# A state-space prelude rearranged: x_proj halves side by side, dt on all partitions, softplus by halves

### What is the reference?

```python
xz = einsum("bld,ed->ble", xn, in_proj_w)          # 256 -> 2 x 512
x_inner, z = split(xz, 2)
xc = silu(causal_conv4(x_inner) + conv_b)          # per channel, 4 taps
x_ssm = einsum("bld,ed->ble", xc, x_proj_w)        # 512 -> 33
dt = softplus(x_ssm[..., -1:] * dt_w + dt_b)       # one dt row, scaled per channel
B, C = x_ssm[..., :16], x_ssm[..., 16:32]
# scan over the sequence, 16 states per channel:
h = exp(dt * A) * h + (dt * xc) * B
y = sum(h * C) + D * xc
out = (y * silu(z)) @ out_proj_w.T + x
```

### What was edited?

- x_proj writes its halves at partitions 0 and 64 of one bank, in place of two banks. Two more products per block, with the dt weights replicated over 128 columns, put the dt row on all partitions directly; the selector product goes.
- The first softplus is made by halves; its linear part moves to VectorE, which also does the corrections, dt and dt·u by halves.
- POOL makes all 64 dbu (before, VectorE made the first), and the diagonals of D and the replicated weights at the start.
- The B rows are broadcast in pieces of 1, 1, 2, 4, 4 and 4, each with its own semaphore and no wait between them; the dt row of the later softplus comes by the same way, as a DMA broadcast.
- The first in_proj block goes through its three kinds of product one after the other, each with its own wait. The second deviation comes ahead of the first xn_high. The order of the C split and the amount of idle TensorE filling change.

```diff
 
 LOGIT_BANK = (ROUTER_BANK, 1)
 IN_ORDER = (0, 1, 2, 4, 3, 5, 6, 7)
-IN_SLOT = (2, 3, 0, 2, 1, 0, 3, 2)
+IN_SLOT = (2, 3, 0, 2, 1, 0, 2, 0)
+DT_BANK, XP_BANK = 6, 2
+B_PIECES = ((0, 1), (1, 2), (2, 4), (4, 8), (8, 12), (12, 16))
 QUARTER = TOK // 4
 
 
-WARM_START, WARM_BETWEEN, WARM_IN_PROJ, WARM_SOFTPLUS, WARM_SCAN = 6, 8, 4, 5, 5
+WARM_START, WARM_BETWEEN, WARM_IN_PROJ, WARM_SOFTPLUS, WARM_SCAN = 6, 8, 4, 10, 5
 WARM_INDEX, WARM_STEP, WARM_TILES = 8, 2, 12
 
 MARK, NO_SCORE = -3.0e38, 3.0e38
...
             dtu = sbs("dtu", [P, 2, TOK])
             dbu = sbs("dbu", [P, 4, TOK])
             with ExitStack() as splitting:
-                cmid = splitting.enter_context(nc.sbuf_tensor("cmid", [2 * NS, TOK], BF16))
+                dt_cols = splitting.enter_context(nc.sbuf_tensor("dt_cols", [P, TOK // P, P], F32))
+                cmid = splitting.enter_context(nc.sbuf_tensor("cmid", [2 * NS, 2 * TOK], BF16))[:, 0:TOK]
                 cres = splitting.enter_context(nc.sbuf_tensor("cres", [2 * NS, 2, TOK], F32))
             hs = sbs("hs", [P, 4, TOK])
-            selrow = sbs("selrow", [NX, P])
             selc = sbs("selc", [3 * 2 * NS, NS, P], BF16)
             ddiag = sbs("ddiag", [P, NQ, P])
             wout = sbs("wout", [P, NQ, D])
...
             load_x(1)
             load_w_in(0)
             load_w_in(1)
-            sp.dma_start(selrow[:], sel_row_d).then_inc(s_sel, 16)
             sp.dma_start(selc[:], sel_c_d).then_inc(s_sel, 16)
             sp.dma_start(wout[:], w_out).then_inc(s_wout, 16)
             sp.dma_start(eb[:], e_bias.rearrange("(a e) -> a e", a=1).to_broadcast([P, E])).then_inc(s_wout, 16)
 
-            for h in range(NH):
-                sp.wait_ge(s_xs[h], 1)
-            sp.dma_start(b_scratch, xs[0:NS, :]).then_inc(s_bw, 16)
+            sp.wait_ge(s_xs, NH)
+            sp.dma_start(b_scratch, xs[:]).then_inc(s_bw, 16)
             sp.wait_ge(s_bw, 16)
             sp.wait_ge(s_winl, 2)
-            for k in range(4):
-                if k:
-                    sp.wait_ge(s_bbc, 16 * k)
-                if k == 2:
+            for k, (a, b) in enumerate(B_PIECES):
+                if a == NS // 2:
                     sp.wait_ge(s_inp, 2 * NQ)
-                src = b_scratch[4 * k:4 * k + 4, :].rearrange("(a n) t -> a n t", a=1).to_broadcast([P, 4, TOK])
-                sp.dma_start(bbc[:, 4 * k:4 * k + 4, :], src).then_inc(s_bbc, 16)
+                src = b_scratch[a:b, :].rearrange("(a n) t -> a n t", a=1).to_broadcast([P, b - a, TOK])
+                sp.dma_start(bbc[:, a:b, :], src).then_inc(s_bbc[k], 16)
+                if a == 2:
+                    sp.dma_start(xdt[:], b_scratch[NX - 1:NX, :].to_broadcast([P, TOK])).then_inc(s_xdt, 16)
 
 
             sp.dma_start(csum[:], sums_d).then_inc(s_con, 16)
-            sp.wait_ge(s_dbu, NS * NQ - 1)
+            sp.wait_ge(s_dbu, NS * NQ)
             sp.wait_ge(s_scan, NS * NQ - 1)
             for b in range(RING):
                 sp.dma_start(wraw[:, b, :], w_shared[b]).then_inc(s_wld[b], 16)
...
                 slot = IN_SLOT[j]
                 rows = slice(j * P, (j + 1) * P)
                 for h in range(NH):
-                    if j == 0:
-                        pe.wait_ge(s_xnl, KD * (h + 1))
                     cols = slice(h * HALF, (h + 1) * HALF)
-                    for k in range(KD):
-                        for n, (w, r) in enumerate(((winh, xnh), (winh, xnl), (winl, xnh))):
+                    for n, (w, r) in enumerate(((winh, xnh), (winh, xnl), (winl, xnh))):
+                        for k in range(KD):
+                            if j == 0 and n == 0:
+                                pe.wait_ge(s_xnh, KD * h + k + 1)
+                            if j == 0 and n == 1:
+                                pe.wait_ge(s_xnl, KD * h + k + 1)
+                            if j == 0 and n == 2:
+                                pe.wait_ge(s_winl, 1)
                             mm = nc.tensor.matmul(ps[:, 2 * slot + h, :], w[:, k, rows], r[:, k, cols],
                                                   start=(k == 0 and n == 0), stop=(k == KD - 1 and n == 2))
                 mm.then_inc(s_inp, 1)
...
             def x_proj(j):
                 pe.wait_ge(s_xc, j + 1)
                 for h in range(NH):
-                    mm = nc.tensor.matmul(ps[0:NX, 2 + h, :], par[:, OFF_XP + j * NX:OFF_XP + (j + 1) * NX],
-                                          xc[:, j, h * HALF:(h + 1) * HALF], start=(j == 0), stop=(j == NQ - 1))
+                    mm = nc.tensor.matmul(ps[h * HR:h * HR + NX, XP_BANK, :], par[:, OFF_XP + j * NX:OFF_XP + (j + 1) * NX],
+                                          xc[:, j, h * HALF:(h + 1) * HALF], start=(j == 0), stop=(j == NQ - 1),
+                                          skip_group_check=True)
+                if j == NQ - 1:
+                    mm.then_inc(s_xp, 1)
+                for h in range(NH):
+                    mm = nc.tensor.matmul(ps[:, DT_BANK + h, :], dt_cols[:, j, :], xc[:, j, h * HALF:(h + 1) * HALF],
+                                          start=(j == 0), stop=(j == NQ - 1))
                     if j == NQ - 1:
-                        mm.then_inc(s_xp[h], 1)
-
-            pe.wait_ge(s_winl, 1)
+                        mm.then_inc(s_dtb, 1)
+
+            pe.wait_ge(s_winh, 1)
             pe.wait_ge(s_par, 16)
 
             for j in range(NQ - 1):
...
             pe.wait_ge(s_conv, 1)
             in_proj(3)
             pe.wait_ge(s_z, 1)
+            pe.wait_ge(s_conv, 2)
+            pe.wait_ge(s_dcol, 1)
             x_proj(0)
             x_proj(1)
             pe.wait_ge(s_conv, 3)
             in_proj(NQ + 1)
             x_proj(2)
             x_proj(3)
-
-            pe.wait_ge(s_sel, 32)
-            for h in range(NH):
-                pe.wait_ge(s_xs[h], 1)
-                mm = nc.tensor.matmul(ps[:, 2 + h, :], selrow[:], xs[:, h * HALF:(h + 1) * HALF], start=True, stop=True)
-            mm.then_inc(s_dtb, 1)
+            pe.wait_ge(s_conv, NQ)
             in_proj(NQ + 2)
-            pe.wait_ge(s_conv, NQ)
+            pe.wait_ge(s_z, 2)
             in_proj(NQ + 3)
 
 
...
                                           start=first, stop=last, skip_group_check=True)
                 mm.then_inc(s_y, 1)
 
-            keep_warm(WARM_SOFTPLUS, 0, xc[:, 0, 0:HALF], HALF).then_inc(s_warm, 1)
+            pe.wait_ge(act_sp, NH)
+            pe.wait_ge(s_lin, NH)
+            keep_warm(WARM_SOFTPLUS, DT_BANK, xc[:, 0, 0:HALF], HALF)
+            pe.wait_ge(s_sel, 16)
             pe.wait_ge(s_z, NQ)
             for q in range(NQ):
                 for k in range(4):
...
 
             deviations_x(0)
             w_in_high(0)
+            deviations_x(1)
             act.wait_ge(s_par, 16)
             xn_high(0)
-            deviations_x(1)
             xn_high(1)
             w_in_high(1)
 
...
                 act.wait_ge(s_inp, IN_ORDER.index(NQ + j) + 1)
                 nc.scalar.activation(sz[:, j, :], pair(IN_SLOT[NQ + j]), ACT.Silu).then_inc(s_z, 1)
 
-            def softplus(q, steps=range(5)):
+            def softplus(q, steps):
 
                 sc, bi = par[:, OFF_DTW + q:OFF_DTW + q + 1], par[:, OFF_DTB + q:OFF_DTB + q + 1]
-                n = 5 * q
-                row = xdt[:] if q else pair(1)
+                row = xdt[:]
+                n = 4 * NH + 5 * (q - 1)
                 if 0 in steps:
-                    if q:
-                        act.wait_ge(s_dt, q)
+                    act.wait_ge(s_dt, q)
+                    act.wait_ge(s_xdt, 16)
                     nc.scalar.activation(sp_abs[:], row, ACT.Abs, scale=sc, bias=bi).then_inc(act_sp, 1)
                 if 1 in steps:
                     act.wait_ge(act_sp, n + 1)
...
             silu_xc(1)
             first_tap(3)
             silu_xc(2)
+            silu_z(1)
             silu_xc(3)
-            silu_z(1)
-
-            act.wait_ge(s_xp[0], 1)
-            nc.scalar.copy(xs[:, 0:HALF], ps[0:NX, 2, :]).then_inc(s_xs[0], 1)
 
             nc.scalar.preload_act_table_set("natural_log_exp_and_others")
 
             nc.scalar.activation(a_sb[:], par[:, OFF_AL:OFF_AL + NQ * NS], ACT.Exp).then_inc(s_ea, 1)
-            act.wait_ge(s_dtb, 1)
-            softplus(0)
-            nc.scalar.copy(xdt[:], pair(1)).then_inc(s_xdt, 1)
+
+            def first_softplus():
+
+                def half(h):
+                    return slice(h * HALF, (h + 1) * HALF)
+
+                for h in range(NH):
+                    act.wait_ge(s_dtb, h + 1)
+                    nc.scalar.activation(sp_abs[:, half(h)], ps[:, DT_BANK + h, :], ACT.Abs, scale=par[:, OFF_DTW:OFF_DTW + 1],
+                                         bias=par[:, OFF_DTB:OFF_DTB + 1]).then_inc(act_sp, 1)
+                for h in range(NH):
+                    act.wait_ge(act_sp, h + 1)
```

(143 more changed lines are left out.)

### What did one profiled run look like?

How to read it: one execution, slowest core, us unless ns; L and a number is a source line. 1 busy time by engine, 2 the same in 40 slices (tenths; PEclk the granted TensorE clock), 3 DMA queues, 4 the chain that set the end, 5 groups by cost and what they waited for, 6 DMA issues and landing times.

```text
span 620.3 us, 9351 instructions
## 1 busy us (share of the span) xinstructions
PE 524.1 (84%) x2673; PEld 283.9 (46%) x2673; DVE 488.1 (79%) x936; ACT 302.4 (49%) x422; POOL 382.9 (62%) x278
## 2 busy tenths in 40 slices
PE   5997877677677767789899889999999999999493
PEld 5753322222223223257578634555555554555272
DVE  5979999999999999978787346767767776777364
ACT  2669433633633323321735545666666666666112
POOL 1706999799799967430210336777777776776343
PEclk9999899999999999999999989999999999999888
DMA  7027400000000000079116295333233332333293
GB/s 211 1 81 296 173 1 1 0 1 0 1 0 1 0 0 0 0 282 386 37 42 249 86 379 217 93 105 111 89 101 106 104 104 93 106 100 97 74 425 113
DMA packets 20329, 66.13 MB, mean 107 GB/s; under 512 B 5276, under 2 KB 8778, under 8 KB 18748
## 3 DMA queue, kind: packets, MB, share of 16 engines
q1 hardware_dynamic: 10508, 42.76, 18.0%
q0 software_dynamic: 7680, 21.51, 11.2%
q10 hardware_dynamic: 2096, 1.31, 0.7%
HBM read 54.75 MB, written 12.91 MB: 109 GB/s over the span
## 4 chain that ended last, share of the span: by engine, by line
PE 38%; DVE 11%; issue 7%; DMA 7%; POOL 5%; ACT 1%; SPq 1%; DVEq 0%; POOLq 0%; ACTq 0%
PE ps L758 13%; PE ps L781 11%; PE ps L771 4%; DVE hs L1336 3%; POOL dbu L1099 3%; DMA yall<-expert_rows 3%; DMA xg<-token_rows,gidx 3%; DVE hs L1330 3%; PE ps L745 3%; PE ps L609 2%; PE ps L651 2%; PE ps L567 1%; PE ps L455 1%; POOL expert_rows L1178 1%; POOL xg L1171 1%
## 5 line engine op out<-in xcount | busy, mean ns | idle before, releaser
L1099 POOL TENSOR_TENSOR dbu<-dtu,bbc 128x1024 f32<-128x1024 f32 x63 | 147.9, 2375 | 34.9 <-DVE dtu L1346 21.6
L1330 DVE TENSOR_TENSOR_SCAN hs<-ps,dbu 128x1024 f32<-128x1024 f32 x64 | 145.5, 2275 | 1.5 <-ACT ps L914 1.0
L914 ACT ACTIVATE ps<-dt,a_sb 128x1020 f32<-128x1020 f32 x64 | 71.2, 1114 | 124.4 <-DVE hs L1330 124.1
L1042 ACT COPY second<-wexp 128x1216 f32 x80 | 96.5, 1206 | 57.2 <-PE ps L781 57.1
L537 PE MATMUL ps<-hs,idn 128*128 128x512 f32 x252 | 121.8, 606 | 1.6 <-DVE sz L1340 1.6
L1178 POOL DMA_INDIRECT expert_rows<-yb,sidx x80 | 81.2, 1015 | 49.3 <-issue 30.1
L758 PE MATMUL ps<-wexp,xt 128*64 x320 | 109.0, 462 | 1.9 <-ACT xt L1028 1.2
L758 PE MATMUL ps<-second,xt 128*64 128x352 f32 x320 | 109.0, 463 | 0.0
L1171 POOL DMA_INDIRECT xg<-token_rows,gidx x80 | 78.2, 978 | 48.4 <-issue 20.7
L525 PE MATMUL ps<-c,selc 96*128 96x512 bf16 x128 | 39.1, 387 | 58.0 <-DVE hs L1336 58.0
L781 PE MATMUL ps<-wexp,hT 88*64 x320 | 86.8, 395 | 0.0
(11 more groups left out here) (213 smaller groups left out, 779.9 us busy)
## 6 DMA issues: line engine op xcount, KB each, us to landing
wexp<-w_exp SPq DMA_DIRECT2D x32, 608.0 KB, 10.3
bbc<-b_scratch SPq DMA_DIRECT2D x4, 2048.0 KB, 7.1
yall<-expert_rows SPq DMA_DIRECT2D x8, 1024.0 KB, 12.3
xg<-token_rows,gidx POOLq DMA_INDIRECT x80
expert_rows<-yb,sidx POOLq DMA_INDIRECT x80, 2.4
wraw<-w_shared SPq DMA_DIRECT2D x3, 384.0 KB, 3.5
x_sb<-x SPq DMA_DIRECT2D x2, 512.0 KB, 4.5
win<-w_in SPq DMA_DIRECT2D x2, 512.0 KB, 7.8
```

The lines of the kernel that those rows point to most:

```text
L914: nc.scalar.activation(dst, src, ACT.Exp, scale=sc).then_inc(s_da, 1)
L1042: nc.scalar.copy(second[:, j % WBUF, :], wexp[:, bass.ds(at, WE)]).then_inc(s_sec, 1)
L1099: nc.gpsimd.tensor_tensor(dbu[:, slot, :], dtu[:, q % 2, :], src, ALU.mult).then_inc(s_dbu, 1)
L1330: nc.vector.tensor_tensor_scan(hs[:, slot4, :], pair(slot2), dbu[:, slot4, :], 0.0, ALU.mult, ALU.add).then_inc(s_scan, 1)
```

### What were the times without the change?

| what | value |
|---|---|
| time, median of 3 runs | 625.43 us (625.0 to 627.46) |
| profiled execution, its time | 622.1 us |
| its span | 620.3 us |
| TensorE (PE) busy | 524.1 us, 84% |
| VectorE (DVE) busy | 488.1 us, 79% |
| ScalarE (ACT) busy | 302.4 us, 49% |
| GpSimd (POOL) busy | 382.9 us, 62% |
| mean granted TensorE clock | 0.979 |

### What was predicted before the run?

The prelude chain across TensorE, ScalarE and VectorE was taken to bound the kernel up to the second scan; first scan 0.5 to 0.9 earlier, late C parts and residual against it, second scan 0 to 1 later: 625.6 us, range 621.8 to 628.8.

### What happened to the run time?

Run time went up by 2.0%.

| what | before | after |
|---|---|---|
| time, median | 625.21 us | 637.92 us (637.36 to 639.91, 4 runs) |
| ratio to before | | 1.0201, 95% interval 1.0168 to 1.0234 |
| profiled execution, its time | 622.1 us | 637.49 us |
| its span | 620.3 us | 635.4 us |
| VectorE busy | 488.1 us | 494.4 us |

The change made the kernel slower by 12.7 us. The scans tell where: the second of the 64 ends 10.02 us later, the last 10.05 later. So what was lost ahead of the second scan stayed lost, and the 62 units behind it on balance neither added nor gave back.

What follows compares the result with a forecast made beforehand.

Steps and rivals of the forecast that it cites:

- the price of the late C parts: VectorE between the first two scans: two last C parts about 1.1 us, second residual 1.21; second scan ends 0 to 1 later.
- its slower case: Residual and C parts stretched by POOL like the first dbu (2.56 against 1.21): second scan 3.5 later, 629 us; slower 0.14.
- The front gives back 0.7: Prelude start: earlier second deviation on ScalarE returns about 1.0 us, eight small POOL operations may cost 0.3; 0.7 earlier.
- A block of x_proj takes 2.7 us, so dt is 0.9 later: TensorE: halves together 0.9, dt products 1.8, so 2.7 a block, not 1.8; old dt row (1.98) goes; second half 0.9 later.
- dt·u ends near 50.9 to 51.4: Softplus by halves on ScalarE and VectorE: the dt·u product ends about where it did, near 50.9 to 51.4 us.
- begin the first product at once: After dt·u, POOL starts the first dbu at once and takes 2.57 us; the first scan comes 0.5 to 0.9 earlier.
- Behind the second scan nothing changes: VectorE alternates scans and multiplies almost without a gap, so the kernel's end moves with the second scan (59.04 us before).

### Why was the prediction wrong?

**The main cause.** The change puts four short VectorE steps (the sign of A, the second residual of C, the last two copies of C) behind dt·u, where POOL has begun its back-to-back products. Each then stood still until POOL's running product ended: 10.81 us for the four, 8.3 more than the 2.52 that they took ahead of dt·u before. From the end of dt·u to the end of the second scan it took 16.07 us instead of 8.12: with the cast of C's middle part, 0.67, some 11.5 came in, and some 3.5 went, as VectorE no longer makes the first product or waits ahead of it. With dt·u itself 2.1 later (52.99 against 50.92) the second scan came 10.0 us late, and the last scan 10.05, of 12.7 that the kernel lost. The rest lies behind the scans.

- *The step that failed: the price of the late C parts.* The forecast took the two last C copies at 1.1 us together and the second residual, 1.21 alone, as hidden beside a running POOL, so that the second scan would end 0 to 1 late. The two copies took 5.18 and the residual 3.40; the sign of A, 0.20 before, was not in the sum and took 2.23. The forecast had seen VectorE's first product take 2.56 beside POOL and kept this for its slower case, but as a stretching by a factor, worth 3.5 us and 629 us. It is a wait for the rest of POOL's instruction, the same 2.0 to 2.2 us for 64 columns as for 1024, so it counts by the number of steps. With one wait added that holds POOL back until the C parts are done, the same four took 2.23, 1.25, 0.42 and 0.69. Moving these four and that cast late, alone, in the kernel before ended the second scan 8.6 late and gave 638.23 us: that part suffices for a loss of this size. With the sign and the copies on ScalarE at the same places the second scan ended at 61.83 instead of 69.06 and the kernel took 632.12.
  The Trainium skill states this as a lock: in "SBUF — State Buffer", section "Who interferes with whom", a VectorE copy, cast or tensor_scalar in a two-port mode, or a VectorE step with two SBUF inputs beside a GpSimd instruction that reads SBUF, contends with GpSimd for ports that both use, and whichever comes first keeps them for its whole instruction. The traces agree: the four ended 0.05, 1.08, 0.28 and 0.55 us after a product of POOL; a copy that began 0.11 ahead of one took its plain 0.42.
- *The front gives back 0.7.* in_proj began at 15.58 instead of 15.87, 0.29 earlier. ScalarE was early as planned, but VectorE's four normalisations began 1.13 us earlier and ended no earlier. The first took 2.19 (1.04 before, 0.40 for each of the others) and ended 0.15 after a product of POOL in both kernels. By these rows it is the same wait; no run tests it at this place.
- *A block of x_proj takes 2.7 us, so dt is 0.9 later.* The halves do run together (1.05 us a block, 1.81 before), but a block took 2.90, and the second half of dt came at 43.81, 2.1 late. With the former x_proj put back, dt·u ended 1.9 us sooner after x_proj's first product, and the kernel took 634.38 us, 3.5 less than changed; the trace shows no more than 1.9 of this.
- *dt·u ends near 50.9 to 51.4.* It ended at 52.99. dt was late, VectorE began the corrections at 47.34 instead of 45.78, right behind the first part of the C split, and the eight half-size steps up to dt·u took 5.65 us where four whole ones took 5.14. POOL did begin the first product at once, as forecast.
- *Behind the second scan nothing changes.* True for the scans (10.02 late, 10.05 late), but not behind them. In the two profiled executions, 15.1 us apart, 2.7 more go up to the finished lists of the experts' rows and 2.4 more from there to the end. The 2.7 go with the clock: this stretch took 76.9 to 77.2 us in the three profiles with a granted clock of 0.50 there (the changed kernel, the four steps late in the kernel before, the copies on ScalarE), and 74.2 to 74.3 in the four without. Whether the change brings this about is not shown: the profiles of three other kernels that hold most of the change have no such stretch, and the kernel before varies by more between its own runs (621.1 to 630.1). From the lists to the end all the other profiles are 1.6 to 3.6 us longer than the one of before, which stays unexplained.

### What carries over to other kernels?

While POOL streams long instructions, each short VectorE step on the critical path that works on SBUF alone can cost nearly a whole POOL instruction (here 2.0 to 2.2 us each): price such steps by their number times the length of POOL's instruction, not by their size. Do them before POOL starts (here 632.87 us instead of 637.92), or give them to ScalarE (632.12); even holding POOL back by one wait brought the second scan 3.5 us forward. And compare the duration of one small instruction with its duration elsewhere: a wait of this kind is shown as busy time.

### What did the runs show of the hardware?

- A VectorE step on 128x64 numbers took 0.20 us with POOL idle and 2.23 beside POOL, and the profile counted all of it as busy. Scans, which read one operand from PSUM, took 2.29 beside POOL and with POOL idle.
- POOL loses as well: its five first products took 13.11 us with VectorE's steps between them, 11.63 where those steps had been done before.
- TensorE's granted clock fell to 0.50 for 16 us in a stage in which TensorE was busy (6.64 of 8 us just before, 16 of 16 in it). The kernel before held 1.00 through the same work, with 6.68 of 8 us just before.
